# Attention and feed-forward block: projection and PV with the rounded operand's products first, score rows cut into even blocks

**Profile.** One profiled execution on the slowest core, in us unless ns is written; L12 is line 12 of the kernel. 1 busy time (PEld: TensorE's weight loads), 2 busy tenths in 40 slices (PEclk: granted clock), 3 DMA queues, 4 the chain that ended last, 5 costly groups with the idle time before them and its releaser, 6 DMA issues.

```text
span 1499.7 us, 28461 instructions
## 1 busy us (share of the span) xinstructions
PE 1423.0 (95%) x8260; PEld 1216.7 (81%) x8260; DVE 1109.0 (74%) x2996; ACT 982.2 (65%) x2350; POOL 502.3 (33%) x623
## 2 busy tenths in 40 slices
PE   5899999999999999999999999999999999998998
PEld 5788888878788888878788888878788888777886
DVE  6887777776787777776687777776787777777555
ACT  5676666776676666776576666676666766664443
POOL 3543333321543333322543333322554333330000
PEclk9999999999899999999899999999999999998999
DMA  3000000000000000000000000000000000000000
GB/s 113 15 2 1 1 2 1 1 1 24 16 2 1 1 2 1 1 1 24 16 2 1 1 2 1 1 1 2 21 1 1 1 1 1 1 25 20 11 18 29
DMA packets 13601, 13.66 MB, mean 9 GB/s; under 512 B 2432, under 2 KB 12160, under 8 KB 13440
## 3 DMA queue, kind: packets, MB, share of 16 engines
q1 hardware_dynamic: 11680, 11.73, 2.5%
q10 hardware_dynamic: 1760, 0.01, 0.1%
HBM read 9.64 MB, written 2.10 MB: 8 GB/s over the span
## 4 chain that ended last, share of the span: by engine, by line
PE 84%; DVE 7%; ACT 5%; issue 3%; DMA 0%; POOL 0%; ACTq 0%; DVEq 0%; SPq 0%; POOLq 0%
PE slot L894 37%; PE outT L894 23%; PE tslot L965 15%; PE tslot L894 9%; DVE outT_lo L810 2%; ACT outT_hi L636 1%; ACT pT_hi L631 1%; ACT probs_odd L623 1%; ACT probs_even L623 1%; DVE block_max L781 1%; DVE pT_lo L805 1%; DVE slot L777 1%; PE tslot L944 1%; DVE bn L727 1%; DMA x<-in_L_attn_x_dram 0%
## 5 line engine op out<-in xcount | busy, mean ns | idle before, releaser
L805 DVE TENSOR_TENSOR pT_lo<-tslot,pT_hi 128x512 fp32r<-128x512 f32 x544 | 374.1, 688 | 187.3 <-ACT pT_hi L631 183.8
L631 ACT ACTIVATE pT_hi<-tslot 128x512 fp32r<-128x512 f32 x544 | 325.1, 598 | 189.3 <-PE tslot L965 188.8
L540 POOL TENSOR_SCALAR probs_odd<-probs_odd,row_inv 128x256 f32<-128x256 f32 (+8 forms) x156 | 164.4, 1059 | 368.5 <-DVE row_inv L700 368.1
L781 DVE TENSOR_REDUCE block_max<-slot 128x1 f32<-128x512 f32 x384 | 252.7, 684 | 27.7 <-PE slot L894 26.9
L540 POOL TENSOR_SCALAR probs_even<-probs_even,row_inv 128x384 f32<-128x384 f32 (+11 forms) x152 | 149.8, 989 | 327.3 <-DVE row_inv L700 327.3
L894 PE MATMUL outT<-pT_hi,v_hi 128*128 128x512 f32 x544 | 251.3, 462 | 2.8 <-DVE pT_lo L805 2.8
L894 PE MATMUL slot<-kT_hi,qT_hi 128*128 128x512 f32 (+2 forms) x640 | 241.8, 378 | 12.1 <-ACT probs_even L623 5.9
L623 ACT ACTIVATE probs_odd<-slot,bias,q_scale 128x512 f32<-128x512 f32 (+1 forms) x320 | 236.3, 740 | 25.2 <-DVE scaled_max L794 23.9
L623 ACT ACTIVATE probs_even<-slot,bias,q_scale 128x512 f32<-128x512 f32 (+2 forms) x320 | 222.1, 698 | 32.2 <-DVE scaled_max L794 31.7
L894 PE MATMUL slot<-kT_lo,qT_hi 128*128 128x512 f32 (+2 forms) x640 | 234.8, 367 | 0.0
L894 PE MATMUL slot<-kT_hi,qT_lo 128*128 128x512 f32 (+2 forms) x640 | 234.3, 366 | 0.0
(11 more groups left out here) (116 smaller groups left out, 2495.2 us busy)
## 6 DMA issues: line engine op xcount, KB each, us to landing
x<-in_L_attn_x_dram SPq DMA_DIRECT2D x4, 512.0 KB, 7.0
w_raw<-in_L_attn_Wq_dram SPq DMA_DIRECT2D x4, 512.0 KB, 3.7
w_raw<-in_L_attn_Wo_dram SPq DMA_DIRECT2D x4, 512.0 KB, 3.8
out_dram<-x SPq DMA_DIRECT2D x16, 128.0 KB, 1.7
w_raw<-in_L_ffn_down_w_dram SPq DMA_DIRECT2D x1, 704.0 KB, 4.8
probs_even<-in_L_ffn_gate_w_dram SPq DMA_DIRECT2D x1, 640.0 KB, 4.9
probs_even<-in_L_ffn_up_w_dram SPq DMA_DIRECT2D x1, 640.0 KB, 6.1
w_raw<-in_L_attn_Wk_dram SPq DMA_DIRECT2D x4, 128.0 KB, 2.3
```

The source lines that it names most:

```text
L540: nc.gpsimd.tensor_scalar(row, row, row_inv[:, i % 2, h:h + 1], 1.0, ALU.mult, ALU.mult).then_inc(probs_ready, 1)
L631: nc.scalar.activation(pT_hi[:, n % PBUFS, :], bank[:, :], ACT.Copy).then_inc(t_hi, 1)
L781: nc.vector.tensor_reduce(block_max[:, a, h, b:b + 1], bank[:, 0:width], AX.X, ALU.max).then_inc(max_done, 1)
L805: nc.vector.tensor_tensor(pT_lo[:, n % PBUFS, :], bank[:, :], pT_hi[:, n % PBUFS, :].bitcast(fp32), ALU.subtract).then_inc(t_free, 1)
```

**Starting point.**

| what | before |
|---|---|
| time, median of three runs | 1500.3 us (1499.52 to 1500.84) |
| profiled execution: its time, its span | 1501.54 us, 1499.7 us |
| TensorE busy | 1423.0 us (95%) |
| VectorE busy | 1109.0 us (74%) |
| ScalarE busy | 982.2 us (65%) |
| GpSimd busy | 502.3 us (33%) |
| share of TensorE in the chain that ended last | 84% |
| TensorE idle before the first PV product, ended by pT_lo | 2.8 us in all |
| TensorE idle before score products, ended by exponentials | 5.9 and 4.5 us (even and odd row tiles) |

**Reference program.**

```python
def reference(x, Wq, Wk, Wv, Wo, gq, gk, gate_w, up_w, down_w, gate_s, up_s, down_s):
    # x: 1 x 2048 x 256, 16 query heads, 4 key/value heads, head size 128
    n = layernorm(x)
    q = rms_norm((n @ Wq).reshape(1, 2048, 16, 128), gq)
    k = rms_norm((n @ Wk).reshape(1, 2048, 4, 128), gk)
    v = (n @ Wv).reshape(1, 2048, 4, 128)
    k, v = repeat(k, 4, axis=2), repeat(v, 4, axis=2)
    attn = softmax(where(causal, einsum('bqhd,bkhd->bhqk', q, k) * 128 ** -0.5, -inf))
    x = x + einsum('bhqk,bkhd->bqhd', attn, v).reshape(1, 2048, 2048) @ Wo
    n = layernorm(x)
    g, u = (n @ gate_w.T) * gate_s, (n @ up_w.T) * up_s    # 704 wide
    return x + ((silu(g) * u) @ down_w.T) * down_s
```

**Change tried.** In the output projection the eight products with outT_hi come first, over all four heads, behind a wait for outT_hi alone; the four products with outT_lo follow behind a wait for outT_lo. In PV the three products keep their order, and the wait for pT_lo moves from ahead of the first to ahead of the third; ahead of the first stands a wait for pT_hi. The score blocks of a row tile keep their number, but are cut at even edges in whole tiles: five tiles are now 2 + 3 where they were 4 + 1. A product still takes at least 256 columns.

```diff
 def score_blocks(i):
 
-    n = (i + 1) * P
-    return [(b, min(BANK, n - b)) for b in range(0, n, BANK)]
+    n = i + 1
+    blocks = -(-n // TPC)
+    edges = [n * b // blocks * P for b in range(blocks + 1)]
+    return [(a, b - a) for a, b in zip(edges, edges[1:])]
...
                             pe.wait_ge(out_ready, g * NT + i + 1)
+                        pe.wait_ge(t_hi, part.h_number(("pT", i, j), g) + 1)
+                        nc.tensor.matmul(outT_bank[:, :], v_hi[:, j * D:(j + 1) * D], pT_hi[:, n % PBUFS, :], start=(j == 0), stop=False)
+                        nc.tensor.matmul(outT_bank[:, :], v_lo[:, j * D:(j + 1) * D], pT_hi[:, n % PBUFS, :], start=False, stop=False)
+
                         pe.wait_ge(t_free, TBANKS + part.t_number(("pT", i, j), g) + 1)
-                        product3(outT_bank[:, :], v_hi[:, j * D:(j + 1) * D], v_lo[:, j * D:(j + 1) * D],
-                                 pT_hi[:, n % PBUFS, :], pT_lo[:, n % PBUFS, :], start=(j == 0), stop=(j == i)).then_inc(pv_done, 1)
+                        nc.tensor.matmul(outT_bank[:, :], v_hi[:, j * D:(j + 1) * D], pT_lo[:, n % PBUFS, :],
+                                         start=False, stop=(j == i)).then_inc(pv_done, 1)
...
-                        pe.wait_ge(out_ready, 1 + g * NT + i + 1)
+                        pe.wait_ge(out_hi, g * NT + i + 1)
                         pe.wait_ge(t_free, tslot_waits)
                         for h in range(GH):
                             o = slice(h * D, (h + 1) * D)
                             w = slice(WO0 + h * HID, WO0 + (h + 1) * HID)
-                            last = product3(bank[:, 0:HID], outT_hi[:, o], outT_lo[:, o],
-                                            w_hi[:, w], w_lo[:, w], start=(h == 0), stop=(h == GH - 1))
+                            nc.tensor.matmul(bank[:, 0:HID], outT_hi[:, o], w_hi[:, w], start=h == 0, stop=False)
+                            nc.tensor.matmul(bank[:, 0:HID], outT_hi[:, o], w_lo[:, w], start=False, stop=False)
+
+                        pe.wait_ge(out_ready, 1 + g * NT + i + 1)
+                        for h in range(GH):
+                            o = slice(h * D, (h + 1) * D)
+                            w = slice(WO0 + h * HID, WO0 + (h + 1) * HID)
+                            last = nc.tensor.matmul(bank[:, 0:HID], outT_lo[:, o], w_hi[:, w], start=False, stop=h == GH - 1)
                         last.then_inc(t_full, part.last_counts if i == NT - 1 else 1)
```

**Predicted.** The prediction took TensorE, busy for 95% of the span, to bound the kernel. Gains of 18 us (projection), 2 us (PV) and 8 us (even blocks) sum to 28 us, less 3 us coming back: 1475 us, range 1466 to 1488.

**After the run.** The kernel now needs 1.6% less time.

The changed kernel takes 1475.6 us (median of four runs, 1474.33 to 1477.08) where the kernel before takes 1500.14 us. The ratio is 0.9837 with a 95% interval of 0.982 to 0.9854: 1.6% faster, 24.5 us (21.9 to 27.0), with 1475 us forecast.

A forecast was written before the change was run, and what follows sets the result against it.

The forecast's parts named there:

- PV: In PV the products keep their order and only the wait moves; 2 us counted of the table's 2.8 us.
- The projection's term: Output projection: eight products needing only outT_hi cover VectorE's pass for outT_lo; 18 us won of 19.1 us of waits.
- What came back: TensorE arrives earlier at transposes behind the projection and at scores waiting for exponentials; 3 us of the gain returned.
- The even blocks: Score products in row tiles of 5, 9 and 13 tiles: 128 fewer padded columns per product, 8 us won.
- strongest way to the other side: Wider masked last blocks in six row tiles release banks 26 us later; about 1502 us; chance of slower 0.03.

**Why the time was right while two of its terms were not.**

**The main cause.** The output projection no longer waits for the remainder of its operand. With this part alone the kernel took 1477.9 us in place of 1500.0, a ratio of 0.9858 (0.9839 to 0.9877), 21.3 of the 24.5 us. With the products in the new order but the old wait ahead of all twelve, the ratio was 0.9997 (0.9987 to 1.0007): not the grouping of the products pays, but that eight of them run while VectorE writes outT_lo, which takes 0.69 us. The prediction had this mechanism.

**The projection's term was too small.** The prediction took 18 us from the 19.1 us of idle time that the profile put down to outT_lo. The traces show more. In a typical wait the first projection product started 0.81 us after the last transpose before and 0.09 us after, 0.73 us less, where the idle time said 0.54. Summed over 64 projections the gap fell by 25.4 us. The difference of 0.19 us is the recorded tail of the transpose ahead, which counts as busy while TensorE already waits. The Trainium skill, "Perfetto Trace Analysis", section "Tensor Engine Instruction (MATMUL, LD_WEIGHTS)", says that the profiler estimates a matmul's end from its size and does not observe it. This trace is in line with that: the starts told the gain (0.73 us) and the recorded ends did not (0.54 us). With what came back taken off, 18 less 3 us had been counted for the projection and 21.3 were measured.

**What came back was about right in size, but not in place.** The prediction held 3 us back, for transposes waiting for a bank that VectorE frees after outT_lo and for scores waiting for exponentials. With the projection alone changed, the starts gave 25.7 us and the time 21.3, so some 4 us came back. TensorE's waits for GpSimd's normalised probabilities rose from 4.1 to 6.1 us and those for pT_lo in PV from 2.8 to 3.8; the transposes named no wait for that bank, and the waits for exponentials rose by 0.3 us only.

**PV was right.** Moving the wait for pT_lo behind the first two products was put at 2 us of the 2.8 us of idle time; alone it gave 2.8 us (ratio 0.9981, 0.997 to 0.9992).

**The even blocks gave nothing, and 8 us had been counted.** The step that failed is that fewer columns on the bounding engine mean less time, whatever the row tile. With the even blocks alone the kernel took 1499.9 us against 1500.0 (ratio 0.9990 to 1.0015). The columns did go: rows of 5 and 9 tiles fell by 2.6 and 2.3 us. But evenness put the widest block last (13 tiles became 3 + 3 + 3 + 4 where they were 4 + 4 + 4 + 1). In rows of 13 and 14 tiles a head has four blocks in four banks, and the fourth block waits for the bank that ScalarE reads last for the head before. That read now covers 512 columns in place of 128 (13 tiles) or 256 (14 tiles), and narrow first blocks bring TensorE there earlier: in the head looked at, slack of 0.46 us became a wait, with 0.30 us between starts in place of 0.17 and 0.34 in place of 0.23 at the next product. On the rows of TensorE's weight loads the waits for exponentials rose from 15.5 to 25.9 us over the kernel. The row of 13 gained nothing and that of 14 lost 3.0 us; rows of 10, 11 and 15 lost 2.6 more (29.12 + 31.44 + 44.22 against 28.00 + 30.78 + 43.44), where the weight loads wait longer as well; rows of 10 and 11 have only three blocks, and the reason for their waits was not followed up. With the same columns and the wide blocks first, the kernel took 1494.3 us, a ratio of 0.996 (0.9947 to 0.9974), and these waits fell back to 16.0 us: the order of widths is worth about 6 us, and it was the cause. Even blocks only where columns go, at 5, 9 and 13 tiles, gave 4.6 us (0.9957 to 0.998).

The prediction named this chain (wider last block, later maximum, later exponentials, later release of the banks) as its strongest way to the other side, priced it at up to 26 us and left 0.03 for a slower kernel. It counted six row tiles with a wider last block; by the cut there are nine, rows of 7, 11 and 15 tiles too, and the same sum gives 15 x 0.134 x 16 = 32 us. The chain came true in part, for about the 8 us that the columns were worth. The release of the bank is shown; what the later maximum adds was not separated from it. The Trainium skill, "Perfetto Trace Analysis", section "Optimization Strategy", says that the same gap coming back on the engine that should be saturated can mean too few buffers for the next tile. Here such waits came back most in rows with as many blocks as banks, as idle time ahead of the weight loads and as longer distances between starts, and hardly as idle time ahead of the matmuls.

That the forecast of 28 - 3 = 25 us met the 24.5 us measured so closely is luck. The blocks fell 8.4 us short of their term, the projection came out 6.3 us above its 18 less the 3 held back, PV 0.8 above its 2, and the parts do not add up to the whole by another 0.8 us, with noise of some 2 to 3 us in each figure. What stays open is why the row of 14 tiles keeps 0.8 us of loss with the wide blocks first; about 0.2 us of it is the price of two products of 384 columns against one of 512 and one of 256 (0.352 and 0.347 us, 48 times).

**What to carry to other kernels.**

A split operand is available in two steps, and the products that need only its first part can start on a wait for that part alone; look for it wherever the bounding engine waits for the remainder, and price it by the distance between starts (here 25.4 us, where the matmuls' idle time named 19.1). Read the waits of the weight loads beside those of the matmuls. When a row is cut into blocks that go round a fixed number of banks, try the narrow block last: in this kernel the last block is the one whose maximum, exponential and bank come back latest, and the order was worth 6 us. Fewer columns on the bounding engine were worth their price here only in stretches where no bank or exponential was due just behind them.

**What the runs showed of the hardware.**

A wait that the record of the matmul before covers leaves no idle time on the matmul rows, but the weight loads show it: a matmul that normally starts 0.17 us behind its forerunner came 0.30 us behind it with no idle time marked, while its weight load marked 0.29 us. Over the kernel with even blocks alone, the named waits for exponentials rose by 0.4 us on the matmul rows and by 10.4 us on the weight loads, while whole rows lost up to 3.0 us. The matmul behind the one that waited was late as well, 0.34 us behind it in place of 0.23.

The granted clock of TensorE dropped to its lower level, 1.2 GHz, for short stretches, most of them near the boundaries between the groups, where TensorE has pauses. In one such place of the kernel before, TensorE was busy for 1.44 of 3.50 us, and the clock then stood at 0.50 (us, busy time and instructions of TensorE, weight loads, VectorE, ScalarE and GpSimd, granted clock, DMA):

```profile
371.00:374.50 3.50, 1.44 (x12) 1.23 (x11) 1.97 (x4) 0.55 (x2) 0.00 (x0) 1.00 0.04 12
374.60:377.80 3.20, 3.11 (x8) 2.54 (x9) 0.00 (x0) 0.15 (x1) 0.00 (x0) 0.50 0.03 8
```

How much of its time a run spends so differs: of 28 runs of the kernel before, the 11 with a mean clock of 0.986 or less averaged 1501.7 us and the 13 with 0.989 or more 1497.9 us. This 3.8 us of spread is as large as the smaller terms. The even blocks alone stood level with the kernel before at either end (1502.6 and 1497.6 us), so the clock did not hide their gain.
